# Graph-attention sums: segments accumulated in PSUM, a split clearing, split VectorE instructions, and a longer load lead

**Trace summary.** How to read it: one execution, slowest core, us unless ns; L and a number is a source line. 1 busy time by engine, 2 the same in 40 slices (tenths; PEclk the granted TensorE clock), 3 DMA queues, 4 the chain that set the end, 5 groups by cost and what they waited for, 6 DMA issues and landing times. The chain is left out here.

```text
span 3197.3 us, 48907 instructions
## 1 busy us (share of the span) xinstructions
PE 2147.4 (67%) x10992; PEld 1473.6 (46%) x10993; DVE 2060.7 (64%) x3850; ACT 1246.2 (39%) x3616; POOL 1712.0 (54%) x1802
## 2 busy tenths in 40 slices
PE   3634777767998479948674599997763566665262
PEld 2322333335555345634564477776652344444141
DVE  7586877778788443353478588888593556666332
ACT  2323333325776312124200476765400566663010
POOL 1586777742555211141554777775467777770324
PEclk9866888868999589978776799999856899985597
DMA  4768898874887277843996788886797555550364
GB/s 141 200 182 229 264 263 261 260 244 137 216 218 196 80 234 260 279 123 121 352 396 236 224 280 274 282 271 221 180 341 195 151 148 148 149 148 15 98 194 151
DMA packets 456713, 668.49 MB, mean 209 GB/s; under 512 B 67154, under 2 KB 334092, under 8 KB 456001
## 3 DMA queue, kind: packets, MB, share of 16 engines
q1 hardware_dynamic: 334017, 357.96, 36.5%
q0 software_dynamic: 87248, 261.86, 27.5%
q10 hardware_dynamic: 35296, 46.90, 4.2%
HBM read 491.69 MB, written 176.23 MB: 209 GB/s over the span
## 5 line engine op out<-in xcount | busy, mean ns | idle before, releaser
L1533 POOL DMA_INDIRECT xn<-table,src_col x572 | 587.4, 1027 | 180.6 <-issue 150.1
L1574 PE MATMUL sum_h_ps<-xn,sum_h_hot 128*128 128x261 f32 (+1 forms) x1936 | 525.4, 414 | 188.1 <-DVE xn L1588 145.8
L1574 PEld LDWEIGHTS sum_h_ps<-xn,sum_h_hot 128*128 128x128 f32 x1936 | 367.8, 200 | 338.4 <-DVE xn L1588 243.9
L1092 POOL DMA_INDIRECT arena_a<-table,src_col x264 | 265.3, 1005 | 269.9 <-issue 188.7
L978 POOL DMA_INDIRECT arena_b<-table,src_col x336 | 318.5, 948 | 111.7 <-issue 110.2
L1588 DVE TENSOR_TENSOR xn<-xn,al 128x514 f32<-128x514 f32 (+1 forms) x352 | 243.8, 693 | 160.9 <-DMA xn<-table,src_col 157.0
L1597 DVE TENSOR_TENSOR arena_a<-arena_a,sum_h_ps 128x522 f32 (+1 forms) x440 | 246.3, 560 | 61.8 <-issue 43.3
L1707 PE MATMUL sum_ps<-xn,sum_hot 128*128 128x264 f32 x880 | 245.1, 405 | 31.9 <-DVE arena_a L1730 12.8
L1690 POOL TENSOR_TENSOR xn<-xn,al 128x264 f32<-128x264 f32 x220 | 158.1, 720 | 168.7 <-DMA xn<-edge_h 166.0
L1009 ACT ACTIVATE xn<-score_ps_en 128x512 f32<-128x512 f32 x220 | 131.4, 597 | 293.4 <-PE score_ps_en L995 292.8
L999 PE MATMUL score_ps_hd<-arena_a,score_hot 128*128 x1320 | 239.5, 331 | 0.0
(11 more groups left out here) (517 smaller groups left out, 4539.9 us busy)
## 6 DMA issues: line engine op xcount, KB each, us to landing
xn<-edge_h SPq DMA_DIRECT2D x220, 264.0 KB, 3.1
edge_h<-arena_b SPq DMA_DIRECT2D x84, 528.0 KB
arena_b<-kept SPq DMA_DIRECT2D x66, 516.0 KB, 5.4
xn_t<-edge_rows SPq DMA_DIRECT2D x110, 256.0 KB, 4.6
score_h_hot<-hots SPq DMA_DIRECT2D x220, 128.0 KB, 13.2
kept<-arena_a ACTq DMA_DIRECT2D x40, 516.0 KB, 8.7
xn<-kept SPq DMA_DIRECT2D x66, 257.0 KB
arena_a<-in_f_w SPq DMA_DIRECT2D x16, 1024.0 KB, 8.6
```

Of the source, the lines that this page charges most:

```text
L1092: pool.indirect_dma_start(rows[:, q, s, :], None, table, bass.IndirectOffsetOnAxis(ap=K.src_col[:, w * SUB + s:w * SUB + s + 1], axis=0)). ...
L1533: pool.indirect_dma_start(rows[w][:, s, 0:RW], None, table, bass.IndirectOffsetOnAxis(ap=K.src_col[:, w * SUB + s:w * SUB + s + 1], axis=0 ...
L1574: ins = pe.matmul(ps[:, u, b, 0:part], lhsT=hot[:, w % QH, s, :], rhs=rows[w][:, s, b * part:(b + 1) * part], start=(s == 0), stop=(s == S ...
```

**Timings so far.**

| what | us |
|---|---|
| median of three executions (lowest, highest) | 3194.65 (3193.55, 3198.88) |
| profiled execution, and its span | 3198.91, 3197.3 |
| VectorE busy, TensorE matmul busy, in the span | 2060.7, 2147.4 |
| 8-head sum: first and last addition to a node tile | 771.7, 1037.6 |
| clearing of all node tiles: 8-head, 4-head, 1-head sum | 5.6, 10.9, 5.5 |
| centring of 5 tiles of keys and values (128x2560), each of 5 | 2.83 |
| second expert network: first and last row load issued | 3008.9, 3139.6 |
| its row loads, issue to landing (median) | 2.9 |
| TensorE's waits in it for those row loads, 46 of them | 45.7 |

**Computes.**

```python
# first layer: 8 heads of 32
ex = jnp.exp(alpha - amax[dst])
denom = jax.ops.segment_sum(ex, dst, num_segments=n)
out = jax.ops.segment_sum(h_src * attn[..., None], dst, num_segments=n)
...
k = _layer_norm(k, ln_k_g, ln_k_b)      # linear attention, 4 heads of 64
v = _layer_norm(v, ln_v_g, ln_v_b)
...
# second layer: gat_conv with 4 heads of 128, then with 1 head of 256
msg = h[src] * alpha[:, :, None]
out = jax.ops.segment_sum(msg, dst, num_segments=N)
...
# second expert network: 32 experts, 256 -> 64 -> 256
h = jax.nn.relu(jnp.einsum('nd,ndh->nh', xf, w1t) + jnp.take(b1, idx, axis=0))
out = jax.nn.relu(jnp.einsum('nh,nhd->nd', h, w2t) + jnp.take(b2, idx, axis=0))
```

**Change tried.**

- In the 8-head sum, all windows of a node tile accumulate in one PSUM bank (tile number modulo 8). TensorE loads the bank number and a semaphore bound from tables, four windows at a time; the tables are made in the first stage. ScalarE copies a finished bank to the node tile and clears it. VectorE builds every one-hot matrix, as two instructions with a per-partition scalar, and multiplies both halves of the rows in one instruction. GpSimd has no work, and VectorE adds and clears nothing in SBUF.
- In the 4-head and 1-head sums the clearing of the node tiles is shared by ScalarE (13 tiles) and VectorE (12).
- The 4-head addition of 522 columns is two instructions of 261.
- In the first linear attention, two instructions over five tiles become five over one tile each.
- In the second expert network the ring has eight buffers, and row loads are issued five tiles ahead.

```diff
+BANKS = 8
...
+
+
+def load_four(engine, values, low, high):
+
+    return engine.bass.values_load_multi_w_load_instructions(values, engines=(engine.engine,), min_val=low, max_val=high)[1]
...
             dve.tensor_scalar(clip[:, :, :], rel[:, :, :], -1.0, float(P), ALU.max, ALU.min).then_inc(s_key, 1)
             step(dve.tensor_reduce(t_f[:, :], passed[:, :, :], AX, ALU.add))
             step(dve.tensor_copy(K.window[:, :], t_f[:, :]))
+            step(dve.tensor_scalar(K.bank[:, 0, :], K.window[:, :], 1, None, ALU.add))
+            step(dve.tensor_scalar(K.bank[:, 1, :], K.window[:, :], BANKS - 1, None, ALU.bitwise_and))
+            step(dve.tensor_copy(key_i[:, :], key_t[:, :]))
+            step(dve.tensor_scalar(K.tile_end[:, 0:NT - 1], key_i[:, :], EB.bit_length() - 1, None, ALU.logical_shift_right))
+            step(dve.memset(K.tile_end[:, NT - 1:NT], W))
             dve.wait_ge(s_key, 1)
...
@@ -833,7 +845,11 @@
                 dve.wait_ge(s_kvout, (c + 1) * U)
                 step(dve.tensor_reduce(gsum[:, :], part, AX, ALU.add))
                 step(dve.tensor_scalar(gmean[:, :], gsum[:, :], 1.0 / MD, None, ALU.mult))
-                dve.tensor_tensor(part, part, gmean[:, :].unsqueeze(2).broadcast_to([P, groups, MD]), ALU.subtract).then_inc(s_cen, 1)
+                near_c = kv[:, c * U:(c + 1) * U, :].rearrange("p t (g d) -> p t g d", d=MD)
+                for t in range(U):
+                    mean_t = gmean[:, t * 2 * MH:(t + 1) * 2 * MH].unsqueeze(2).broadcast_to([P, 2 * MH, MD])
+                    ins = dve.tensor_tensor(near_c[:, t], near_c[:, t], mean_t, ALU.subtract)
+                ins.then_inc(s_cen, 1)
                 x_c = K.x[:, c * U:(c + 1) * U, :]
                 ins = dve.tensor_tensor(x_c, x_c, bias[:, 0, :].unsqueeze(1).broadcast_to([P, U, D]), ALU.add)
...
                 step(dve.reciprocal(grstd[:, :], gstd[:, :]))
-                step(dve.tensor_tensor(part, part, grstd[:, :].unsqueeze(2).broadcast_to([P, groups, MD]), ALU.mult))
+                for t in range(U):
+                    rstd_t = grstd[:, t * 2 * MH:(t + 1) * 2 * MH].unsqueeze(2).broadcast_to([P, 2 * MH, MD])
+                    ins = dve.tensor_tensor(near_c[:, t], near_c[:, t], rstd_t, ALU.mult)
+                step(ins)
...
-        s_ready, s_act, s_sum, s_acc, s_pad, s_one, s_away = (st.sem(n) for n in ("ready", "act", "sum", "acc", "pad", "one", "away"))
+        s_ready, s_act, s_sum, s_acc, s_pad, s_one, s_away, s_clear = (
+            st.sem(n) for n in ("ready", "act", "sum", "acc", "pad", "one", "away", "clear"))
+        half = NT // 2 + 1
...
 
+            none = K.eps[:, 0:1].unsqueeze(2).broadcast_to([P, half, acc.shape[2]])
+            act.activation(acc[:, 0:half, :], none, ACT.Copy, scale=0.0).then_inc(s_clear, 1)
...
                 window = dve.value_load(K.window[0:1, bass.ds(w, 1)], min_val=0, max_val=NT - 1)
                 dve.wait_ge(s_sum, w + 1)
                 dve.wait_ge(s_acc, w + 1)
-                out = acc[:, window, :].rearrange("p (b c) -> p b c", b=B)
-                dve.tensor_tensor(out, out, ps[:, j % U2, :, 0:part], ALU.add).then_inc(s_acc, 1)
+                for b in range(B):
+                    out = acc[:, window, b * part:(b + 1) * part]
+                    ins = dve.tensor_tensor(out, out, ps[:, j % U2, b, 0:part], ALU.add)
+                ins.then_inc(s_acc, 1)
 
             if by_act:
                 dve.memset(one[:, :], 1.0).then_inc(s_one, 1)
-            dve.memset(acc, 0.0).then_inc(s_acc, 1)
+            same = K.eps[:, 0:1].unsqueeze(2).broadcast_to([P, NT - half, acc.shape[2]])
+            dve.tensor_tensor(acc[:, half:, :], same, same, ALU.subtract).then_inc(s_acc, 1)
             message(0, 0)
             message(0, 1)
+            dve.wait_ge(s_clear, 1)
...
@@ -1623,20 +1650,15 @@
     H, acc = H0, K.acc0
     R = DH0 + 1
     with Stage(prog, "sum0") as st:
-        Q, U2, J = 10, 4, 20
-        AHEAD = 4
+        Q, J = 10, 20
         al = K.al[:, 0:WS * H].rearrange("p (s h) -> p s h", h=H)
         rows = K.xn[:, :, :].rearrange("p t d -> p (t d)")[:, 0:Q * SUB * ROW0].rearrange("p (q s r) -> p q s r", q=Q, s=SUB)
-        by_dve = [j for j in range(J) if j % 5 == 4]
-        by_act = [j for j in range(J) if j not in by_dve]
-        made = {j: n for n, j in enumerate(by_act)}
         hot = st.sbuf("hot", [P, Q, SUB, P])
-        away = st.sbuf("away", [P, 2, SUB, P])
-        one = st.sbuf("one", [P, 1])
-        ps = st.psum("ps", [P, U2, 512])
-        s_zero = st.sem("zero")
+        none = st.sbuf("none", [P, ROW0])
+        ps = st.psum("ps", [P, BANKS, 512])
+        s_none = st.sem("none")
         s_rows = [st.sem(f"rows{q}") for q in range(Q)]
-        s_one, s_away, s_hot, s_hot2, s_msg0, s_msg1, s_sum, s_acc = (st.sem(n) for n in ("one", "away", "hot", "hot2", "msg0", "msg1", "sum", "acc"))
+        s_hot, s_msg, s_sum, s_free, s_out = (st.sem(n) for n in ("hot", "msg", "sum", "free", "out"))
         turns = W // J
...
@@ -1650,104 +1672,57 @@
 
         @block.scalar
         def _(act):
-            NA = len(by_act)
-
-            def distance(i, n):
-                w, d = i * J + by_act[n], i * NA + n
-                act.wait_ge(s_hot, d + 1)
-                for s in range(SUB):
...
-                act.activation(hot[:, j % Q, :, :], away[:, n % 2, :, :], ACT.Relu, bias=one[:, 0:1], scale=-1.0).then_inc(s_hot, 1)
-
...
-            for n in range(NA):
-                if n + 1 < NA:
-                    distance(turns - 1, n + 1)
-                one_hot(turns - 1, n)
+            act.wait_ge(s_none, 1)
+            for t in range(NT):
+                end = act.value_load(K.tile_end[0:1, t:t + 1], min_val=1, max_val=W)
+                act.wait_ge(s_sum, end + Q)
+                act.activation(acc[:, t, :], ps[:, t % BANKS, 0:ROW0], ACT.Copy).then_inc(s_out, 1)
+                act.wait_ge(s_out, t + 1)
+                if t + BANKS < NT:
+                    act.activation(ps[:, t % BANKS, 0:ROW0], none[:, :], ACT.Copy).then_inc(s_free, 1)
...
         @block.gpsimd
         def _(pool):
             st.clear_stale(pool)
-            with aligned(pool, 0, turns) as i:
-                for j in range(J):
-                    w, q = i * J + j, j % Q
-                    pool.wait_ge(s_rows[q], 16 * (i * (J // Q) + j // Q + 1))
-                    pool.nop(nofuse=True)
-                    view = rows[:, q, 1, :].rearrange("p (h r) -> p h r", h=H)
-                    pool.tensor_tensor(view, view, al[:, bass.ds(w * SUB + 1, 1), :].rearrange("p s h -> p (s h)").unsqueeze(2).broadcast_to([P, H, R]),
-                                       ALU.mult).then_inc(s_msg1, 1)
 
         @block.tensor
         def _(pe):
             pe.sem_inc(s_sum, Q)
+            pe.wait_ge(s_none, 1)
+            for u in range(BANKS):
+                ins = pe.matmul(ps[:, u, 0:ROW0], lhsT=K.ident[:, :], rhs=none[:, :], start=True, stop=True)
+            ins.then_inc(s_free, BANKS)
             with aligned(pe, 0, turns) as i:
                 for j in range(J):
-                    w, q, u = i * J + j, j % Q, j % U2
-                    if j in made:
-                        pe.wait_ge(s_hot, i * len(by_act) + made[j] + 3)
-                    else:
-                        pe.wait_ge(s_hot2, i * len(by_dve) + by_dve.index(j) + 1)
-                    pe.wait_ge(s_msg0, w + 1)
-                    pe.wait_ge(s_msg1, w + 1)
-                    pe.wait_ge(s_acc, w + 1)
+                    w, q = i * J + j, j % Q
+                    if j % 4 == 0:
+                        needs = load_four(pe, K.bank[0:1, 0, bass.ds(w, 4)], 1, NT)
+                        banks = load_four(pe, K.bank[0:1, 1, bass.ds(w, 4)], 0, BANKS - 1)
+                    pe.wait_ge(s_hot, w + 1)
+                    pe.wait_ge(s_msg, w + 1)
+                    pe.wait_ge(s_free, needs[j % 4])
                     for s in range(SUB):
-                        ins = pe.matmul(ps[:, u, 0:ROW0], lhsT=hot[:, q, s, :], rhs=rows[:, q, s, :], start=(s == 0), stop=(s == SUB - 1))
+                        ins = pe.matmul(ps[:, bass.ds(banks[j % 4], 1), 0:ROW0].rearrange("p a c -> p (a c)"), lhsT=hot[:, q, s, :], rhs=rows[:, q, s, :],
+                                        start=False, stop=(s == SUB - 1), skip_group_check=True)
                     ins.then_inc(s_sum, 1)
 
         @block.vector
         def _(dve):
             def message(i, j):
                 w, q = i * J + j, j % Q
+                dve.wait_ge(s_sum, w + 1)
+                for s in range(SUB):
+                    ins = dve.tensor_scalar(hot[:, q, s, :], K.iota_row[:, :], K.rel_col[:, bass.ds(w * SUB + s, 1)], None, ALU.is_equal)
+                ins.then_inc(s_hot, 1)
                 dve.wait_ge(s_rows[q], 16 * (i * (J // Q) + j // Q + 1))
-                view = rows[:, q, 0, :].rearrange("p (h r) -> p h r", h=H)
```

(82 more changed lines are left out.)

**Forecast.** It took VectorE to bound the 8-head sum, and DMA or TensorE the second expert network once row loads came earlier. Sum: 3195 - 30 - 33 - 6 + 6 + 2 = 3134 us, range 3098 to 3165.

**After the run.** Run time went down by 1.8%.

| kernel | median us (lowest to highest) | runs |
|---|---|---|
| before | 3194.88 (3193.55 to 3198.88) | 4 |
| changed | 3138.98 (3136.38 to 3140.28) | 4 |

The ratio is 0.9822, with a 95% interval of 0.9805 to 0.9839: 51 to 62 us less. On another chip, beside the last experiments, the two kernels gave 0.9823 (0.9805 to 0.9842). The profiled execution of the changed kernel spans 3138.3 us.

A forecast was written before the change was run, and what follows sets the result against it.

The forecast's parts named there:

- 8-head sum: 8-head sum: a window falls from 1.22 us to 1.1 to 1.15 us, clearing of 5.6 us goes: 30 us saved.
- plus the new loads of bank numbers: 8-head sum: TensorE's floor of 0.95 us a window, with the added loads given no size.
- the 5.6 us of clearing: 8-head sum: this clearing goes too, counted within the 30 us saved.
- The forecast's own sign of being wrong: Slower overall if bank-number loads stalled TensorE over 1.5 us every fourth window and the 4-head sum took VectorE's whole 35 us.
- The 55 us: Added time in the slower case, 3195 + 55 + 35 - 39, near 3245 us; slower given a chance of 0.04.
- Second expert network: Second expert network: five tiles of lead take away most of the 45.7 us of row-load waits: 33 us saved.
- the 1.5 us that the DMA's share had given as the floor: Second expert network: DMA at 1.5 us a tile, or TensorE, limits what the longer lead can save.
- Shared clearing: Starts of two sums: shared clearing shortens them by about 4 and 2 us, 6 us saved.
- Split addition: 4-head sum: 35 us more VectorE time, most of it filling idle time; 6 us charged.
- The price of 160 ns a window: 4-head sum: twice 428 ns against 694 ns for one addition, 160 ns more a window, or 35 us of VectorE time.
- Centring and scaling: First linear attention: splitting these instructions costs 1 us.
- The new tables: First stage, where the tables are made: they cost 1 us.

The follow-up runs named there:

- the last experiments: Follow-up runs on another chip; there the changed kernel, run once more without an edit, took 3136.62 us, ratio 0.9823 to the kernel before.

**Why the prediction of 3134 us held, though four of its terms did not.**

The kernel took 3139.0 us for a forecast of 3134 us: 1.8% less than the 3194.9 us before (ratio 0.9822, 0.9805 to 0.9839). The main cause is the second expert network, where eight buffers and row loads issued five tiles ahead cut its time from 132.2 to 87.8 us, 44 of the 59 us between the two traces. The mechanism of that term was right. That the sum came out within 5 us was luck: the 8-head sum gave 19 us less than forecast, the expert network 11 us and the centring 6 us more, and the rest is a few us either way, part of it scatter between single traces.

**8-head sum: forecast 30 us less, measured 10.6 us less.** The step that failed is the sentence that TensorE needs 0.95 us a window "plus the new loads of bank numbers": the loads were named and never priced, and VectorE at 1.10 to 1.15 us a window was taken for the limit. The windows took 1.18 us. TensorE's sequencer loads eight values every four windows, and each value brings a bounds check, a register operation of 0.146 us and an assertion of 0.018 us: one pair of loads holds it for 3.1 to 3.4 us, and with every pair done twice the sum took 164.6 us more, over 55 pairs. The multiplications sent ahead cover over 2 us of that, and 0.9 us is idle time at every fourth window. When the bounds check of half the values was left out, with the same loads, the sum took 223.9 us instead of 259.7 us from its first to its last multiplication, and the kernel 3096.2 us instead of 3136.6 us on the same chip. VectorE, once it was the limit, needed 1.0 us a window and not 1.10: its two compares and its product overlap, so they take less than their mean lengths add up to. With half of the checks gone, the whole stage with its clearing was 46.5 us shorter than before the change (238.8 us for 285.3 us), so the rewrite was worth more than the forecast 30 us, and the checks of the bank numbers alone took 36 us of it back.

Three smaller errors stand beside it. The forecast called VectorE, busy 32.4 of 40 us before the change, the only engine with its time filled; the same row has TensorE at 36.2 us. From 1.22 us to 1.10 or 1.15 us a window is 26 or 15 us, of which the forecast took the upper end; the way from the first to the last multiplication fell by 8.4 us, from 268.1 to 259.7 us. And of the 5.6 us of clearing hardly any was on the path: the first multiplication came 0.9 us sooner behind the softmax (13.7 us for 14.6 us). The forecast's own sign of being wrong was a stall above 1.5 us at every fourth window; the stall was 0.9 us, below that mark, and it was enough to set the pace, since 0.95 + 0.9 / 4 is 1.18 us a window. The 55 us that it priced for that case don't come out of its numbers either: 0.95 + 1.5 / 4 = 1.33 us a window is 23 us more than 1.22 us in 220 windows.

**Second expert network: forecast 33 us less, measured 44.4 us less.** The mechanism was right, the size too small. The forecast counted the 45.7 us of waits for row loads and took most of them, and in the changed kernel these waits are gone. A tile took 87.8 / 56 = 1.57 us afterwards, next to the 1.5 us that the DMA's share had given as the floor, with the DMA at 0.88 to 0.92 and TensorE busy 35 of 40 us. With eight buffers and the old lead of two tiles it took 114.1 us: 18 us of the gain belong to the deeper ring, for which the forecast had no term, and 26 us to the lead. What the deeper ring shortens is shown in part only.

**Shared clearing: forecast 6 us less at two starts.** In the 4-head sum the first multiplication came 7.3 us sooner after the start of its block, for a forecast of 4 us. The forecast counted VectorE's shorter clearing and left out GpSimd's first gather, which lasts until the long VectorE instruction beside it has ended: 13.8 us beside one memset of 10.9 us, 6.5 us beside a half-size instruction of 6.7 us, and 0.95 us beside 25 short memsets that take 13.7 us together. VectorE's own time counts as well: with those 25 memsets the multiplications began 14.7 us after the start of the block, later than with the shared clearing (12.8 us), and with 12 short memsets and ScalarE's half 9.6 us after it. Most of the earlier start is given back in the loop: with the single memset put back the block took 442.1 us, for 441.9 and 443.6 us in the two traces of the changed kernel. In the 1-head sum no gain shows.

**Split addition: forecast 6 us more, measured -2 to +6 us.** The price of 160 ns a window was too high: two additions of 421 ns overlap and keep VectorE 0.76 us where one kept it 0.70 us. That part of the added time would disappear in idle time was right in kind: 60 ns more in each of 220 windows, 13 us of VectorE time, made the block 4.3 us longer (444.9 us for 440.6 us, one trace each) when the kernel before got the split alone, and the whole time gave a ratio of 1.0006 (0.9994 to 1.0019). In the changed kernel, going back to one addition brought the 4-head block to 433.8 us, from 437.4 to 443.6 us. The split made no run faster.

**Centring and scaling: forecast 1 us more, measured 4.6 us less.** The sign was wrong, because only VectorE's time was added up. The two instructions of 2.83 us, which read two SBUF operands, held GpSimd's gathers back: the longest took 3.49 us before and 1.70 us after, the last one started at 257.9 and at 239.2 us. The last gathers, and the stores behind them, had ended the stage. Reductions of the same length with one operand stand in both kernels, and the gathers beside them took 0.95 us. With the long instructions put back the next stage started at 273.0 us, where all eleven traces with short ones have 264.3 to 268.7 us. The new tables, forecast at 1 us, don't show: they are made at 70 us, and the first gather starts at 102.8 us in both traces.

**What stays open.** The stages without an edit between the first expert network and the 4-head sum are 5.3 us shorter in the trace of the changed kernel. The kernel before with nothing but the split addition shows 4.0 us there too, and over all traces these stages take 730 to 743 us, so this is taken for the scatter of single traces. Why a load of four values took up to 1.03 us when it was moved two windows away from its partner, and loads of ten 1.1 to 2.4 us, was not settled. Nor was what part of the time added by loading twice, or ten windows at a time, is due to the lower clock granted there (0.84 and 0.80 for 0.99). Whether what remains of the shared clearing is 0 or 3 us was not settled either.

**What to carry to other kernels.**

When an engine's addresses come from memory, price the sequencer first: count the loaded values times their checks, compare this with the time of the work that is already sent ahead, and keep each batch of loads below it. Batching more is no way out by itself: ten windows at a time, with the same number of checks, made this sum 110 us longer. A busy table in which no engine is full, at full clock, can mean a sequencer. The word "issue" behind the weight loads doesn't settle it, since the kernel before had more of it; that the waits are as many as the pairs of loads, and the rows of the sequencer itself, do. And where GpSimd issues gathers, cut the long VectorE instructions beside it that read two SBUF operands, and long memsets, into short ones; leave the reductions. This pays as long as VectorE isn't itself what the stage waits for.

**What the runs showed of the hardware that was not expected.**

- Each value that TensorE's sequencer loads with a bounds check has 0.146 us of register operation and 0.018 us of assertion, and gaps between them; a pair of loads of four values holds it for 3.1 to 3.4 us in all. Without the checks of half the values the pair took 2.0 to 2.1 us, and 35.8 us of 259.7 us went. The Trainium skill, "DMA: Bandwidth & Descriptors", section "Latency and other measured facts", gives a floor of about 600 ns for a tensor load. The traces disagree: in the changed kernel the median is 332 ns for four values, and with ten values at a time it is 1,756 ns.
- GpSimd's gather waits for some VectorE instructions that run beside it, to their end: 13.76 us beside a memset of 10.93 us, 6.48 us beside a difference of 6.68 us with two SBUF inputs, and 0.95 us beside 25 short memsets. The Trainium skill, "SBUF — State Buffer", section "Who interferes with whom", says that VectorE and GpSimd share a port pair that is held for a whole instruction, by a VectorE instruction with two SBUF inputs against GpSimd's reads. The traces agree for the two-input instructions: gathers of up to 3.49 us beside products and differences of 2.83 us, and of at most 1.70 us once these were cut to 0.69 us. For an instruction with at most one SBUF input outside the two-port modes it says that nothing is held up. The reductions of 2.82 us agree, with gathers of 0.94 to 0.95 us beside them; the memset, which has no input, held a gather for 13.76 us here, and in which mode it ran no trace shows.
- Two additions of 421 ns that follow one another take 0.76 us, and two compares of 280 ns 0.47 us: these instructions of VectorE overlap by some 80 to 90 ns, so that sums of mean lengths come out too high (1.26 us of means were 1.0 us a window). Memsets do not: 25 of 493 ns took 13.7 us, 0.55 us each.
